# A gated attention and feed-forward block: the front's x placed in PSUM as fp32r high and low parts, the expert product in four parts

### What does this kernel compute?

```python
def xattn(key, value, query):                    # layer 0, per batch
    sim = einsum('ncs,nds->ncd', key, query) * KC ** (-0.5)
    sim = softmax(sim, axis=1)
    return einsum('ncd,nds->ncs', sim, value)

def ffn(hidden_states):
    logits = hidden_states @ gate_w                         # 512 x 8
    routing_weights, _ = top_k(logits, 2)
    h = relu(hidden_states @ up_w) ** 2                     # 512 x 1024
    shared_out = h @ down_w                                 # 1024 x 512
    expert_out = (hidden_states @ fc1_w) @ expert_w         # 512 x 256, 256 x 256
    routed_out = (expert_out * sum(routing_weights)) @ fc2_w    # 256 x 512
    return _layernorm(shared_out + routed_out, ln_gamma, ln_beta)

x = x + tanh(g_xattn[0]) * xattn(ctx, ctx, _layernorm(x))
x = x + tanh(g_ffn[0]) * ffn(_layernorm(x))
```

### What does the change do?

`place_x` no longer multiplies the fp32 identity with fp32 x. ScalarE makes an fp32r copy of the identity and the high part of x of batches 0 and 1 (into `v_hi`, which is free in the front), VectorE the low parts (into `v_lo`), and TensorE places x as two fp32r matmuls, identity times high part and identity times low part. Both placements now come first in their bank and `attend` closes the sum; `place_x(0)` moves ahead of `scores(0, 1)`. `expert_fc2` is cut along its inner dimension into four parts of three matmuls, each waiting only for its own half of fc2; three of them stand ahead of `transpose_h(0, 0)` and one behind the turned halves. Before, six matmuls stood ahead and six behind.

```diff
         ident = sb("ident", [P, P])
+        ident_r = sb("ident_r", [P, P], F32R)
...
             def place_x(b):
 
-                if b:
+                if b == 0:
+                    pe.wait_ge(ctxT_ready, nth(0, 0))
+                else:
                     pe.wait_ge(tanh_ready, 1)
-                pe.wait_ge(x_loaded[b], 16)
-                mm = pe.matmul(attended_bank(0, b)[:], ident[:], xs[:, b, :], start=b == 1, stop=b == 0)
-                if b == 0:
-                    mm.then_inc(attended, 1)
+                pe.wait_ge(ident_r_ready, 1)
+                pe.wait_ge(x_hi_ready, b + 1)
+                pe.matmul(attended_bank(0, b)[:], ident_r[:], v_hi[:, b, :], start=True, stop=False)
+                pe.wait_ge(x_lo_ready, b + 1)
+                pe.matmul(attended_bank(0, b)[:], ident_r[:], v_lo[:, b, :], start=False, stop=False)
 
             def attend(n, b):
                 if is_first(n):
 
                     pe.wait_ge(probs_ready, nth(n, b))
-                    mm = pe.matmul(attended_bank(n, b)[:], probs[:, b, :], ctx[:, b, :], start=b == 0, stop=b == 1)
-                    if b:
-                        mm.then_inc(attended, 1)
+                    pe.matmul(attended_bank(n, b)[:], probs[:, b, :], ctx[:, b, :], start=False, stop=True
+                              ).then_inc(attended, 1)
                     return
...
-            def expert_fc2(c):
+            def expert_fc2(c, k):
 
                 pe.wait_ge(expertT_lo_ready, 1)
-                pe.wait_ge(hi_ready["fc2"], hi_done("fc2"))
-                pe.wait_ge(lo_ready["fc2"], lo_done("fc2"))
+                pe.wait_ge(hi_ready["fc2"], k + 1)
+                pe.wait_ge(lo_ready["fc2"], k + 1)
                 pe.wait_ge(probs_ready, nth(0, c))
-                product(out_w_bank[c][:],
-                        [(expertT_hi[:, k, c * P:(c + 1) * P], expertT_lo[:, k, c * P:(c + 1) * P],
-                          fc2_hi[:, k, :], fc2_lo[:, k, :]) for k in range(KL)], True, True
-                        ).then_inc(out_w_made, 1)
+                mm = product(out_w_bank[c][:],
+                             [(expertT_hi[:, k, c * P:(c + 1) * P], expertT_lo[:, k, c * P:(c + 1) * P],
+                               fc2_hi[:, k, :], fc2_lo[:, k, :])], k == 0, k == KL - 1)
+                if k == KL - 1:
+                    mm.then_inc(out_w_made, 1)
...
             spread_gates()
             transpose_q(0, 1)
             transpose_expert()
+            place_x(0)
             scores(0, 1)
             attend(0, 0)
-            place_x(0)
             place_x(1)
             attend(0, 1)
-            expert_fc2(0)
+            expert_fc2(0, 0)
+            expert_fc2(1, 0)
+            expert_fc2(0, 1)
             transpose_h(0, 0)
             for a in range(2):
                 transpose_h_half(a)
-            expert_fc2(1)
+            expert_fc2(1, 1)
             first_both()
...
+            def x_hi_part(b):
+
+                act.wait_ge(x_loaded[b], 16)
+                copied(v_hi[:, b, :], xs[:, b, :], x_hi_ready)
...
+            act.wait_ge(ident_ready, 1)
+            copied(ident_r[:], ident[:], ident_r_ready)
+            x_hi_part(0)
             ctxT_part(0, 0)
             qT_part(0, 0)
+            x_hi_part(1)
             ctxT_part(0, 1)
...
+            def x_lo_part(b):
+                dve.wait_ge(x_hi_ready, b + 1)
+                rest(v_lo[:, b, :], xs[:, b, :], v_hi[:, b, :], x_lo_ready)
...
             make_q(0, 0)
+            x_lo_part(0)
             make_q(0, 1)
             score_max(0, 0)
             qT_part(0, 1)
             whole_probs(0)
+            x_lo_part(1)
             score_max(0, 1)
             expertT_lo_part()
             whole_probs(1)
```

More of the change, by code:

```diff
@@ L179, in flamingo_block @@
         ident_ready = sem("ident_ready")
+        ident_r_ready = sem("ident_r_ready")
         half_ready = sem("half_ready")
@@ L217, in flamingo_block @@
         attended = sem("attended")
+        x_hi_ready = sem("x_hi_ready")
+        x_lo_ready = sem("x_lo_ready")
         x1_ready = sem("x1_ready")
```

### Where does the old version spend its time?

One profiled execution on the slowest core, in us unless ns is written; L12 is line 12 of the kernel. 1 busy time (PEld: TensorE's weight loads), 2 busy tenths in 40 slices (PEclk: granted clock), 3 DMA queues, 4 the chain that ended last, 5 costly groups with the idle time before them and its releaser, 6 DMA issues.

```text
span 151.5 us, 2743 instructions
## 1 busy us (share of the span) xinstructions
PE 143.5 (95%) x936; PEld 129.2 (85%) x936; DVE 95.1 (63%) x229; ACT 65.4 (43%) x122; POOL 56.6 (37%) x67
## 2 busy tenths in 40 slices
PE   7799899999999999999999999999999999999960
PEld 7674599999888899998888899998888999988960
DVE  1657877866886696888389975876294613131524
ACT  3369599977471108655112058541230264620000
POOL 1127899999918904321046113318001100000101
PEclk9999999999999999999999999999999999999996
DMA  5899998974124611542444401013301020000102
GB/s 146 276 347 362 339 389 282 232 137 149 58 82 145 196 69 69 134 129 89 139 149 144 127 0 69 0 69 118 90 0 69 0 74 0 0 2 4 69 0 69
DMA packets 17296, 18.26 MB, mean 121 GB/s; under 512 B 2052, under 2 KB 11780, under 8 KB 17284
## 3 DMA queue, kind: packets, MB, share of 16 engines
q1 hardware_dynamic: 16756, 17.59, 36.0%
q0 software_dynamic: 528, 0.52, 2.2%
HBM read 13.39 MB, written 4.19 MB: 116 GB/s over the span
## 4 chain that ended last, share of the span: by engine, by line
PE 90%; DMA 3%; DVE 3%; SPq 1%; issue 1%; DVEq 0%
PE down_bank L480 12%; PE down_bank L482 12%; PE down_bank L481 12%; PE up_bank L482 8%; PE up_bank L481 8%; PE up_bank L480 8%; PE down_bank L521 5%; PE lat_bank L480 4%; PE lat_bank L482 4%; PE lat_bank L481 4%; DMA ctx<-in_ctx_dram 3%; PE tok_bank L487 1%; PE ctx_bank L481 1%; PE ctx_bank L480 1%; PE ctx_bank L482 1%; PE latT_bank L655 1%
## 5 line engine op out<-in xcount | busy, mean ns | idle before, releaser
L480 PE MATMUL up_bank<-hT_hi,up_hi 128*128 128x256 f32 x96 | 27.3, 284 | 0.0
L480 PE MATMUL down_bank<-down_hi,act_hi 128*128 128x512 f32 (+1 forms) x72 | 27.2, 377 | 0.0
L482 PE MATMUL up_bank<-hT_hi,up_lo 128*128 128x256 f32 x96 | 27.2, 283 | 0.0
L481 PE MATMUL up_bank<-hT_lo,up_hi 128*128 128x256 f32 x96 | 27.1, 283 | 0.0
L482 PE MATMUL down_bank<-down_hi,act_lo 128*128 128x512 f32 (+1 forms) x72 | 26.5, 368 | 0.0
L481 PE MATMUL down_bank<-down_lo,act_hi 128*128 128x512 f32 (+1 forms) x72 | 26.4, 367 | 0.0
L1369 POOL TENSOR_TENSOR rstd_y<-rstd_y,neg_half 128x1 f32<-128x1 f32 x8 | 4.4, 547 | 50.3 <-DVE rstd_y L1018 43.9
L1369 POOL TENSOR_TENSOR rstd_x<-rstd_x,neg_half 128x1 f32<-128x1 f32 x16 | 9.3, 607 | 28.0 <-DVE rstd_x L1018 15.7
L865 ACT ACTIVATE up_bank<-up_bank 128x512 f32<-128x512 f32 x12 | 7.0, 585 | 29.1 <-PE up_bank L482 29.1
L480 PEld LDWEIGHTS up_bank<-hT_hi,up_hi 128*128 128x128 f32 x96 | 18.4, 191 | 0.3
L481 PEld LDWEIGHTS up_bank<-hT_lo,up_hi 128*128 128x128 f32 x96 | 18.4, 191 | 0.2
(11 more groups left out here) (172 smaller groups left out, 328.7 us busy)
## 6 DMA issues: line engine op xcount, KB each, us to landing
xs<-in_x_dram SPq DMA_DIRECT2D x8, 256.0 KB, 3.6
ctx<-in_ctx_dram SPq DMA_DIRECT2D x8, 256.0 KB, 2.9
raw<-in_L_ffn_up_w_dram SPq DMA_DIRECT2D x4, 512.0 KB, 8.2
raw<-in_L_ffn_down_w_dram SPq DMA_DIRECT2D x4, 512.0 KB, 4.7
out_dram<-xs SPq DMA_DIRECT2D x7, 256.0 KB, 2.0
raw<-in_L_ffn_fc_w_dram SPq DMA_DIRECT2D x2, 512.0 KB, 7.7
raw<-in_ctx_dram SPq DMA_DIRECT2D x16, 64.0 KB, 2.7
q_scratch<-raw SPq DMA_DIRECT2D x4, 256.0 KB, 2.2
```

What stands on the lines that cost most here:

```text
L480: pe.matmul(to, a_hi, b_hi, start=begins, stop=False)
L481: pe.matmul(to, a_hi, b_lo, start=False, stop=False)
L482: mm = pe.matmul(to, a_lo, b_hi, start=False, stop=ends)
```

### How long did it take before?

| what | value |
| --- | --- |
| median of 3 runs | 152.92 us (152.62 to 153.0) |
| the profiled execution: its own time, its span | 153.25 us, 151.5 us |
| PE busy | 143.5 us (95% of the span) |
| DVE, ACT, POOL busy | 95.1, 65.4, 56.6 us (63%, 43%, 37%) |
| share of PE in the chain that ended last | 90% |
| mean granted clock | 0.99 of full speed |

### Did it help?

New time over old: 0.9964, so close to no change.

| | before | changed |
| --- | --- | --- |
| median | 153.03 us (16 runs) | 152.54 us (16 runs) |
| ratio to before, 95% interval | | 0.9964 (0.995 to 0.9977) |
| the profiled execution: time, span | 153.25, 151.5 us | 152.55, 150.8 us |
| PE, DVE, ACT busy | 143.5, 95.1, 65.4 us | 142.9, 96.4, 66.7 us |

The ratio is a gain of 0.55 us of 153.03 (0.35 to 0.77). It leaves out one execution of before (155.02 us) and two of the changed kernel (154.71 us, and 205.15 us at a mean granted clock of 0.66, which nothing here explains), while the medians count all of them.

What follows compares the result with a forecast made beforehand. TensorE, busy from 23 us on, was taken to bound the kernel, its end moving with the first up product's start; 0.4 + 0.4 us, less a little for hand-overs, gave 0.7 us: 152.2 us predicted, range 151.75 to 152.65.

Steps and rivals of the forecast that it cites:

- A cap that the forecast had right: Last attention product on TensorE: held by probs, ready at 12.92 us, it runs from about 13.1 to 14.0 us, not to 14.56.
- The first 0.4 us: Front, placements of x: 1.72 to about 0.95 us, one off the path; batch 1's statistics and turned h 0.4 us earlier.
- the second 0.4 us: Before up: three of six expert times fc2 matmuls go ahead into the wait for h; up, 0.4 us after its low part, is held by it.
- The low parts of x fell into waits of VectorE: VectorE ahead of the second row maximum: 0.73 us of wait for a low part of some 0.6 us.
- TensorE's granted clock stayed at 1.00: Opposite case: the clock drops in the thinned front, or second scores and maximum slip over 0.5 us: 153.5 us; slower 0.07.
- TensorE was busy in all of the 115 us: From 23 us on TensorE is busy throughout the stretch examined (17.00 of 17.00 us), so the end moves with up's start.

Runs made afterwards that it cites:

- the half of the saving: Changed kernel with batch 0's fp32r placement behind the second scores and batch 1 placed in plain fp32, its high and low part left out: 152.49 us, ratio 0.9953.

### Why the forecast of a gain held, and which term of it was too large

The forecast was 152.2 us, a gain of 0.7 us: 0.4 us because the shorter placements of x bring turned h and its low part earlier, and 0.4 us because fewer matmuls of expert times fc2 stand between turned h and the first up product, less a little. The measured gain is 0.55 us (ratio 0.9964, 0.995 to 0.9977), and in the traces, counted from the start of the second scores, up starts 0.51 us earlier ("the second scores" are the score matmuls of batch 1, and the start of up is that of its second matmul). The time came out 0.3 us above the forecast. It lies inside the range of 151.75 to 152.65 us, by 0.11 us, though one of the two terms was nearly nothing and the other came out in part by luck.

**Main cause: the four back-to-back products in front of batch 1's statistics became shorter, until probs took over.** Before, two attention products and two placements of x, 0.86 us each, ran on TensorE from the end of the second scores to 14.57 us, and batch 1's layernorm, h and the first up product hung on that end. As fp32r high and low parts a placement takes 0.47 us. The product now ends 4.16 instead of 4.61 us after the start of the second scores, and the low part of h 8.65 instead of 9.10 us: 0.45 us, where the forecast said 0.4. With the placement changed alone and expert times fc2 left as before, the kernel took 152.65 us (ratio 0.9974, 0.9954 to 0.9993) and up started 0.44 us earlier.

**A cap that the forecast had right, and how soon it is reached.** It said that the last attention product (that of batch 1) would be held by probs, the softmax weights of batch 1 that VectorE finishes. It is: TensorE waits 0.5 us for them. Of the 1.25 us of TensorE's time that the change takes off this stretch (0.86 us by batch 0, whose placement leaves it, 0.39 us by batch 1), 0.45 us arrive at the end of the product. With batch 0's placement in fp32r but left behind the scores, and batch 1's left in fp32, only 0.39 us are saved on TensorE, and 0.40 us arrive. The other 0.86 us bring 0.05.

**A product after a wait is longer.** The last attention product takes 1.14 us in the chain when it comes after the wait for probs, and 0.87 us when it follows another matmul, as before and with only the half of the saving. These 0.27 us are a part of why the cap comes so soon: at 0.87 us the product would have ended 0.72 us earlier than before instead of 0.45. The Trainium skill, "TensorE: Matmul & The Clock Gate", section "Part 2: What happens when you issue a matmul", says that a lone matmul shows the time that it needs to leave the array, which a stream of them hides behind the next. The trace agrees in kind, with 0.27 us.

**The first 0.4 us came out nearly right in part by luck, since its errors cancel.** The forecast let the product take no longer than in a stream and gave 0.1 us to the placement ahead of the second scores, so that it would end 0.56 us earlier; then it let VectorE, busy with the statistics of batch 0, begin those of batch 1 only 0.4 us earlier. Measured, the product took 0.27 us more, the placement cost nothing (both kernels start the second scores 3.23 us after the turning of batch 1's ctx), and VectorE held nothing back: it waited 0.21 us for the product, so all of the product's 0.45 us went through to the low part of h. On the clock the product did end at 13.99 us where 14.0 was forecast, but 0.13 us of that are loads that landed earlier.

**The step that failed: the second 0.4 us.** The forecast took this gain from moving three more matmuls of expert times fc2 ahead of turned h, so that up would begin as soon as the low part of h is there. It was read as the distance from the low part of h, ready at 19.06 us, to the end of the six matmuls at 19.47 us. But up doesn't start at the moment its operand is ready. Where it has to wait for the low part, its second matmul starts 0.30 us after that part's end (18.48 to 18.78 us): 0.09 us pass to the first instruction, and the first matmul after a wait takes 0.36 us in the chain instead of 0.12. Behind the six matmuls, in a stream, the second up matmul started 0.36 us after the same event (19.06 to 19.42 us). Only 0.06 us could be won. With expert times fc2 in four parts and x placed as before, up started 0.06 us earlier and the kernel took 153.13 us, ratio 1.0009 (0.9984 to 1.0034), no gain; with the placement changed alone up started 0.07 us later than with both. The term of 0.4 us was 0.06 to 0.07 us.

**What held.** The low parts of x fell into waits of VectorE (0.68 us in one of 0.73 us), TensorE's granted clock stayed at 1.00 in the front, and TensorE was busy in all of the 115 us from 20 to 135 us, so that the start of up was carried to the end: 132.0 us of span behind its second matmul, 132.1 before, and 132.0 in each of the four other kernels with fp32r placements.

**Still open.** The times alone put the gain between 0.35 and 0.77 us, so whether a few tenths of it are lost or won behind the front in most executions can't be said. One candidate is the landing of fc1's low part by DMA, 0.1 us before its use in the profiled execution of before and 0.6 us before it in the changed kernel's. With only expert times fc2 in four parts it landed 0.1 us before its use again, and that product began 0.4 us later after the start of up than before; that TensorE waited for this landing is not shown, as no run took the landing away.

### What carries over to other kernels?

When an engine's chain is shortened, find the next thing that the same instruction waits for and stop there: here the first 0.39 us of saving gave 0.40 us, and 0.86 us on top gave 0.05. And don't compare the end of a stream on TensorE with the moment an operand becomes ready as if the two were the same kind of time: add the start after a wait (here 0.30 us to the second matmul) to the latter. Fronts of two executions are best compared from an event behind the loads, since the start of the second scores differed by up to 0.6 us between kernels here (9.38 to 10.02 us), with the landing of the loads.

### What did the runs show of the hardware?

**Slow matmuls in the front at a shown clock of 1.00.** The profiled execution with batch 1 placed in fp32 (154.5 us) has its second scores 1.95 us later than the changed kernel's, at 11.78 us. Timeline of TensorE:

```profile
6.82 1.11 PE L491 MATMUL up_bank<-ident,ctx 128*128 128x128 f32 x4 [0.49 <-DMA ctx<-in_ctx_dram]
7.73 1.91 PE L525 MATMUL down_bank<-ctxT,qT 128*128 128x128 f32 x8
```

The same instructions in the changed kernel:

```profile
6.60 0.66 PE L491 MATMUL up_bank<-ident,ctx 128*128 128x128 f32 x4 [0.79 <-DMA ctx<-in_ctx_dram]
...
7.09 1.06 PE L525 MATMUL down_bank<-ctxT,qT 128*128 128x128 f32 x8
```

The steps are 1.7 to 1.8 times as long (1.11 against 0.66 us, 1.91 against 1.06 us) though the granted clock reads 1.00 from 6.5 to 9.5 us in both. That they ran at the lower of the clock's two levels would fit, but isn't shown. From the matmuls that turn expert_w on, 0.60 us for four in both, they are equal. The four that turn q of batch 0, at 5.1 us, took 0.66 us in the changed kernel and 1.06 us with the placement changed alone, in an execution of 152.81 us. The Trainium skill, "TensorE: Matmul & The Clock Gate", section "What's actually happening", says that the number of slow matmuls at the start differs from run to run of the same kernel; the traces agree, between kernels whose matmuls up to there are the same. Of the 1.95 us, 0.22 are the load, which landed later (6.82 against 6.60 us), and the rest, 1.7 us, goes with the slow matmuls. What decides it in this front wasn't tried.
